# Second attention of a vision tower: softmax sums from a column of ones beside the values, own keys of 65 columns, flights of scores interleaved

### What does this kernel compute?

```python
def attn(x, sc_token, W_qkv, W_proj, b_proj):          # x: [images, 65, 192]
    xt = concat([x, broadcast(sc_token)], axis=1)      # 65 own + 196 shared tokens
    q, k, v = split_heads(xt @ W_qkv)                  # 12 heads of 16
    attn = softmax(q @ k.T * 16 ** -0.5, axis=-1)
    out = (attn @ v)[:, :65]
    return out @ W_proj + b_proj
```

### What was edited?

Three things change. The strips of the values are filled with ones where no value lies, so that row 16 of a head's strip of the contexts is its sum; the second set of products with the tile of ones is gone, and instead the contexts are copied from PSUM to `ysum`, and one matmul with the constant `sum_of` per one or two groups spreads row 16 over its strip, which ScalarE inverts. The own keys are no longer padded from 65 to 98 columns, and the shared keys are kept once instead of once per image. In TensorE's order, the own values' projection moves from ahead of the third pair of scores to behind the fifth, in two halves, the flights are cut in a shared and an own part with a pair of scores between, and flight 2 moves ahead of the last turn of the maxima. Each exponential becomes two instructions.

```diff
@@ -110,7 +110,8 @@
     halves = p[:, None] % D1 == p[None, :] % D1
     causal = np.where(np.arange(N)[None, :] >= p[:, None], 1.0, 0.5)
     shift = p[:, None] % HP == DH
-    return np.concatenate([ident, halves, causal, shift], 1).astype(np.float32)
+    sum_of = p[:, None] == p[None, :] // HP * HP + DH
+    return np.concatenate([ident, halves, causal, shift, sum_of], 1).astype(np.float32)
 
 
 def spreads():
...
@@ -236,12 +239,14 @@
         cut[0] = 0
 
 
-        kcat = part(128, NG, IMAGES, KEYS)
-        kown = part(128, NG, IMAGES, SCH)
+        kall = part(128, NG, IMAGES * KEYS)
+
+        kown = part(128, NG, IMAGES, N)
 
         qmax = part(128, NG, T)
 
         bE = part(SCH, HEADS, 3 * T)
+        ysum = part(128, NG, T)
         binv = part(128, NG, T)
         cut[0] = 0
 
...
@@ -385,6 +391,8 @@
         EXPS_BEFORE = (0, 1, 3, 0)
 
         CONTEXT_BANKS, EXPS_BEFORE_CONTEXTS = (4, 5, 6), (5, 5, 7)
+
+        SUMS = ((7, 0, 2), (2, 2, 3))
         SPREAD_BANKS = (6, 7, 2, 3)
         GROUPS = [(i, g) for i in range(IMAGES) for g in range(NG)]
 
@@ -577,18 +585,16 @@
 
 
             wait(pool, c_full, LAYERS - 1, 4)
-            pool.memset(v[:, :, :], 0.0).then_inc(b_zero, 1)
+
+            pool.memset(v[:, :, :], 1.0).then_inc(b_zero, 1)
             wait(pool, p_add, LAYERS - 1, 4)
             pool.memset(mwide, 0.0).then_inc(b_zero, 1)
-            wait(pool, y_0, OUTS[f"f{LAYERS - 1}"], 1)
-            pool.memset(kown[:, :, :, :], 0.0).then_inc(b_zero, 1)
 
             wait(pool, l_xc, 2, 2)
             wait(pool, l_rs, 2, 1)
             pool.tensor_tensor(uT[:, :, :], xc[:, :, :], over(ln_rstd[:, :], 2), ALU.mult).then_inc(l_done.sem, 1)
-            pool.wait_ge(b_zero, 3)
             pool.wait_ge(b_kd, 2)
-            pool.tensor_scalar(kown[:, :, :, 0:N], kcat[:, :, :, SC:KEYS], shift_row, None, ALU.add).then_inc(b_zero, 1)
+            pool.tensor_scalar(kown[:, :, :, :], k_own, shift_row, None, ALU.add).then_inc(b_zero, 1)
 
             for p in range(0, E // 2, 2):
                 pool.wait_ge(r_sqr, p + 2)
@@ -775,8 +781,7 @@
 
             for g in range(NG):
                 act.wait_ge(b_sc, 1)
-                for i in range(IMAGES):
-                    act.activation(kcat[:, g, i, 0:SC], bank[:, g, 0:SC], ACT.Identity, bias=shift_row).then_inc(b_sca, 1)
+                act.activation(kall[:, g, N:KEYS], bank[:, g, 0:SC], ACT.Identity, bias=shift_row).then_inc(b_sca, 1)
             ln_block(2)
             act.wait_ge(b_zero, 1)
             act.wait_ge(b_qkv, 3)
@@ -784,18 +789,19 @@
                            ACT.Copy).then_inc(b_va, 1)
             for h, n, b in EXPS:
                 act.wait_ge(b_st, h + n)
-                act.activation(bE[:, h:h + n, :], bank[0:SCH, b:b + n, 0:3 * T], ACT.Exp).then_inc(b_ex, 1)
-
-            def inverse_sums(g, n, at):
-
-                b = CONTEXT_BANKS[g]
-                act.wait_ge(b_y, g + n)
-                act.activation(binv[:, g:g + n, :], bank[:, b:b + n, 256:256 + T], ACT.Ln).then_inc(b_ln, 1)
-                act.wait_ge(b_ln, at)
-                act.activation(binv[:, g:g + n, :], binv[:, g:g + n, :], ACT.Exp, scale=-1.0).then_inc(b_inv, n)
-
-            inverse_sums(0, 2, 1)
-            inverse_sums(2, 1, 2)
+                act.activation(bE[:, h:h + n, 0:2 * T], bank[0:SCH, b:b + n, 0:2 * T], ACT.Exp)
+                act.activation(bE[0:N, h:h + n, 2 * T:3 * T], bank[0:N, b:b + n, 2 * T:3 * T], ACT.Exp).then_inc(b_ex, 1)
+
+            for k, (b, g0, g1) in enumerate(SUMS):
+                if g0:
+                    act.wait_ge(b_y, g1)
+                    act.activation(ysum[:, 2, :], bank[:, CONTEXT_BANKS[2], 0:T], ACT.Copy).then_inc(b_ys, 1)
+                act.wait_ge(b_ss, k + 1)
+                s = bank[:, b, 0:(g1 - g0) * T].rearrange("p (g t) -> p g t", g=g1 - g0)
+                steps[0] += 1
+                act.activation(binv[:, g0:g1, :], s, ACT.Ln).then_inc(a_step, 1)
+                act.wait_ge(a_step, steps[0])
+                act.activation(binv[:, g0:g1, :], binv[:, g0:g1, :], ACT.Exp, scale=-1.0).then_inc(b_inv, 1)
             ln_block(3)
             ready(ACT.Sigmoid)
 
@@ -1106,7 +1112,7 @@
                 n = g1 - g0
                 dve.wait_ge(b_qkv, 1)
                 x = ln_rstd.rearrange("p (i n) -> p i n", i=IMAGES).unsqueeze(1).broadcast_to([128, n, IMAGES, N])
-                dve.tensor_tensor(kcat[:, g0:g1, :, SC:KEYS],
+                dve.tensor_tensor(k_own[:, g0:g1, :, :],
                                   bank[:, 4, g0 * T:g1 * T].rearrange("p (g i n) -> p g i n", g=n, i=IMAGES),
                                   x, ALU.mult).then_inc(b_kd, 1)
                 dve.wait_ge(b_qkv, 2)
@@ -1135,9 +1141,14 @@
             for k in range(9, 12):
                 largest(k)
             with_maxima(2)
-            for g in range(NG):
-                dve.wait_ge(b_inv, g + 1)
-                dve.tensor_tensor(yT[:, g, :], bank[:, CONTEXT_BANKS[g], 0:T], binv[:, g, :], ALU.mult).then_inc(b_yd, 1)
+            dve.wait_ge(b_y, 2)
+            b = CONTEXT_BANKS[0]
+            dve.tensor_copy(ysum[:, 0:2, :], bank[:, b:b + 2, 0:T]).then_inc(b_ys, 1)
+            dve.wait_ge(b_ys, 1)
+            for k, (_, g0, g1) in enumerate(SUMS):
+                dve.wait_ge(b_inv, k + 1)
+                dve.wait_ge(b_ys, k + 1)
+                dve.tensor_tensor(yT[:, g0:g1, :], ysum[:, g0:g1, :], binv[:, g0:g1, :], ALU.mult).then_inc(b_yd, 1)
             for c in range(2):
                 wait(dve, (y_0, y_1)[c], OUTS["b"], 1)
                 dve.scalar_tensor_tensor(hT[:, c, :], bank[:, c, 0:T], vecs("b_proj", c), hT[:, c, :],
@@ -1602,7 +1613,7 @@
                     pe.wait_ge(b_mx, k - 1)
                 for x in range(2):
                     r = rows_of(2 * half + x)
-                    last = mm(bank[0:N, 2 * (k % 2) + x, 0:KEYS], qs[r, g, i * N:(i + 1) * N], kcat[r, g, i, :], True, True)
+                    last = mm(bank[0:N, 2 * (k % 2) + x, 0:KEYS], qs[r, g, i * N:(i + 1) * N], kall[r, g, i * N:i * N + KEYS], True, True)
                 last.then_inc(b_s, 1)
 
             def maxima_turned(g):
@@ -1614,7 +1625,7 @@
                     last = pe.transpose(bank[:, 7, i * N:(i + 1) * N], mwide[:, g, i, :], ident[0:N, 0:N])
                 last.then_inc(b_mt, 1)
 
-            def scores_by_key(f):
+            def by_key_shared(f):
 
                 flight = FLIGHTS[f]
                 pe.wait_ge(b_qm, flight[-1][0] // HG + 1)
@@ -1623,11 +1634,15 @@
                 for j in range(2):
                     for h, b in flight:
                         r, g = rows_of(h % HG), h // HG
-                        mm(bank[0:SCH, b, j * T:(j + 1) * T], kcat[r, g, 0, j * SCH:(j + 1) * SCH], qmax[r, g, :], True, True)
+                        mm(bank[0:SCH, b, j * T:(j + 1) * T], kall[r, g, N + j * SCH:N + (j + 1) * SCH], qmax[r, g, :], True, True)
+
+            def by_key_own(f):
+
+                flight = FLIGHTS[f]
                 for i in range(IMAGES):
                     for h, b in flight:
                         r, g = rows_of(h % HG), h // HG
-                        last = mm(bank[0:SCH, b, 2 * T + i * N:2 * T + (i + 1) * N], kown[r, g, i, :],
+                        last = mm(bank[0:N, b, 2 * T + i * N:2 * T + (i + 1) * N], kown[r, g, i, :],
                                   qmax[r, g, i * N:(i + 1) * N], True, True)
                         if i:
                             last.then_inc(b_st, 1)
@@ -1636,67 +1651,82 @@
 
                 pe.wait_ge(b_ex, EXPS_BEFORE_CONTEXTS[g])
                 b = CONTEXT_BANKS[g]
-                for of_sums in range(2):
-                    at = 256 * of_sums
-                    for j in range(2):
-                        for x in range(HG):
-                            h = g * HG + x
-                            w = ones[0:SCH, 0:HP] if of_sums else vsp[:, j, h, :]
-                            mm(bank[rows_of(x), b, at:at + T], w, bE[:, h, j * T:(j + 1) * T], not (of_sums or j), False)
-                    for i in range(IMAGES):
-                        for x in range(HG):
-                            h = g * HG + x
-                            w = ones[0:N, 0:HP] if of_sums else vp[:, i, h, :]
-                            last = mm(bank[rows_of(x), b, at + i * N:at + (i + 1) * N], w,
-                                      bE[0:N, h, 2 * T + i * N:2 * T + (i + 1) * N], False, bool(of_sums) and i == IMAGES - 1)
+                for j in range(2):
+                    for x in range(HG):
+                        h = g * HG + x
+                        mm(bank[rows_of(x), b, 0:T], vsp[:, j, h, :], bE[:, h, j * T:(j + 1) * T], j == 0, False)
+                for i in range(IMAGES):
+                    for x in range(HG):
+                        h = g * HG + x
+                        last = mm(bank[rows_of(x), b, i * N:(i + 1) * N], vp[:, i, h, :],
```

(48 more changed lines are left out.)

### What did one profiled run look like?

How to read it: one execution, slowest core, us unless ns; L and a number is a source line. 1 busy time by engine, 2 the same in 40 slices (tenths; PEclk the granted TensorE clock), 3 DMA queues, 4 the chain that set the end, 5 groups by cost and what they waited for, 6 DMA issues and landing times.

```text
span 291.6 us, 7074 instructions; the slowest of 8 cores (288.3 to 291.6 us)
## 1 busy us (share of the span) xinstructions
PE 271.0 (93%) x2598; PEld 235.3 (81%) x2598; DVE 112.5 (39%) x298; ACT 101.2 (35%) x307; POOL 62.3 (21%) x82
## 2 busy tenths in 40 slices
PE   7799998999798999999899989899999878999996
PEld 7788984988498999997589849899999744898674
DVE  3236349435835212103843493423202357012321
ACT  2234136422834232213552364333213413313450
POOL 7201115121501232111421151005115020000020
PEclk9999799999979999999999997999999999558999
DMA  6999799997507099896517560609400000000000
GB/s 142 261 275 213 194 253 283 336 343 219 210 1 245 6 246 274 218 292 193 164 77 230 178 213 28 165 3 278 156 3 2 0 0 2 2 2 0 3 0 16
DMA packets 26033, 41.77 MB, mean 143 GB/s; under 512 B 11848, under 2 KB 18184, under 8 KB 26000
## 3 DMA queue, kind: packets, MB, share of 16 engines
q1 hardware_dynamic: 25856, 41.13, 48.1%
q10 hardware_dynamic: 144, 0.20, 0.2%
HBM read 41.22 MB, written 0.10 MB: 142 GB/s over the span
## 4 chain that ended last, share of the span: by engine, by line
PE 78%; DVE 10%; issue 5%; DMA 3%; ACT 2%; POOL 1%; SPq 0%; DVEq 0%; ACTq 0%; POOLq 0%
PE bank L1187 76%; DMA ring<-in_weights 3%; DVE kz L1007 2%; DVE big L956 2%; ACT big L706 1%; PE bank L1390 1%; DVE sm L972 1%; DVE big L1014 1%; DVE bias L1120 1%; DVE v L1031 1%; POOL big L551 1%; DVE mx L963 1%; DVE sm L973 0%; ACT big L701 0%; PE bank L1614 0%
## 5 line engine op out<-in xcount | busy, mean ns | idle before, releaser
L1187 PE MATMUL bank<-big,ring 128*128 128x130 f32 (+1 forms) x640 | 67.8, 280 | 0.2
L1187 PEld LDWEIGHTS bank<-big,ring 128*128 128x128 f32 (+1 forms) x640 | 60.6, 170 | 6.0 <-issue 4.0
L1187 PE MATMUL bank<-xn,ring 128*128 128x130 f32 (+1 forms) x384 | 35.2, 278 | 0.0
L1187 PEld LDWEIGHTS bank<-xn,ring 128*128 128x128 f32 (+1 forms) x384 | 33.4, 189 | 1.0
L576 POOL TENSOR_TENSOR big<-big 128x390 f32<-128x390 f32 x16 | 17.6, 1118 | 62.3 <-ACT big L767 31.8
L1187 PE MATMUL bank<-ug,ring 128*128 128x130 f32 (+1 forms) x288 | 28.7, 282 | 0.5 <-DVE ug L949 0.5
L1081 DVE TENSOR_TENSOR big<-big 128x390 f32<-128x390 f32 x16 | 12.1, 768 | 42.5 <-ACT big L767 35.7
L1187 PEld LDWEIGHTS bank<-ug,ring 128*128 128x128 f32 (+1 forms) x288 | 25.7, 189 | 2.4 <-issue 1.5
L767 ACT ACTIVATE big<-bank 128x390 f32<-128x390 f32 x32 | 13.7, 503 | 36.5 <-PE bank L1187 36.5
L1187 PE MATMUL bank<-big,v 128*128 128x130 f32 (+2 forms) x192 | 21.3, 343 | 1.4 <-DVE big L1014 1.4
L1187 PE MATMUL bank<-mean_of 128*128 128x128 f32 x112 | 19.1, 331 | 1.6 <-DVE mean_half L828 1.6
(11 more groups left out here) (191 smaller groups left out, 345.4 us busy)
## 6 DMA issues: line engine op xcount, KB each, us to landing
ring<-in_weights SPq DMA_DIRECT2D x55, 576.0 KB, 6.9
ring<-in_weights SPq DMA_DIRECT2D x16, 384.0 KB, 6.8
ring<-in_weights SPq DMA_DIRECT2D x1, 480.0 KB, 7.1
ring<-in_weights SPq DMA_DIRECT2D x1, 292.0 KB, 2.8
big<-in_patches ACTq DMA_DIRECT2D x1, 192.0 KB, 3.2
big<-in_patches SPq DMA_DIRECT2D x1, 192.0 KB, 3.0
ring<-in_weights SPq DMA_DIRECT2D x4, 48.0 KB, 5.6
ring<-in_weights SPq DMA_DIRECT2D x3, 64.0 KB, 5.4
```

The costliest lines, as they stand in the source:

```text
L1187: return pe.matmul(dst, lhs, rhs, start=start, stop=stop)
```

### How long did it take before?

| | before |
|---|---|
| time, median of 3 runs | 293.43 us (293.14 to 296.3) |
| time of the profiled execution | 293.13 us |
| its span, slowest core (core 3) | 291.6 us (288.3 to 291.6 over the cores) |
| mean granted TensorE clock, core 3 | 0.953 (0.953 to 0.970 over the cores) |
| PE busy / PEld busy | 271.0 us (93%) / 235.3 us (81%) |
| DVE / ACT / POOL busy | 112.5 / 101.2 / 62.3 us |

### What was expected?

TensorE was taken to bound the stage, busy throughout at half its clock from about 248 us. The terms -3.9 - 1.0 - 1.5 + 1.2 = -5.2 us gave 288.2 us, range 284.8 to 291.0.

### What happened to the run time?

New time over old: 1.0322, so slower.

The kernel after took 304.16 us, the median of 4 runs (302.12 to 311.82), against 293.31 us before. The ratio is 1.0322 with a 95% interval of 1.0272 to 1.0373: slower by 3.2%, where 288.2 us had been forecast. Ratios leave out executions in which the cores of one die ran over 1% longer at a lower granted clock, or which took over 1.5% more than the fastest of the same kernel.

A forecast was written before the change was run, and what follows sets the result against it.

The forecast's parts named there:

- The step that failed: Own values' projection, moved behind the fifth pair of scores, fills time in which TensorE would wait for maxima: 1.0 us gained.
- The rival: In the interleaved scores the clock falls some 8 us earlier, doubling roughly 7 us of matmuls: about 295.5 us; slower 0.04.
- a clock that does not fall: Case in which the denser scores keep the clock from falling: the time ends nearer 284.5 us.
- The flights: Flight 2, ahead of the last turn, hides partly behind the maxima; with the split flights 1.5 us gained.
- The sums and the tail: Products with ones removed, 3.9 us gained; copy, spreads and hops added, less warming matmuls and a hidden inversion, net plus 1.2 us.
- the first copy: Copy of the contexts, added for the sums: it stalls TensorE some 0.7 us.
- The narrower own keys: Own keys made narrower: they stream as many columns and give nothing.

### Why was the prediction wrong?

The change made the kernel 3.2% slower (ratio 1.0322) where 1.8% faster was forecast. The main cause is the move of the own values' projection: with that projection alone put back to its old place, ahead of the third pair of scores, and all else changed, the kernel is no slower than before (ratio 0.9918, interval 0.9875 to 0.9961; 0.997 over all ten of its executions under 300 us), and with that move alone made in the kernel before it is slower (1.0175, interval 1.0063 to 1.0288). It acts mainly through TensorE's granted clock, which fell 3.1 to 4.6 us after the first score on all cores, in place of 11.1 to 14.2 us on seven of them. A second loss came on top, a late fall of the clock in the feed-forward on the slowest core, and that one does not need the move.

**The step that failed** is the one that said that behind the fifth pair the projection fills time in which TensorE would wait, worth 1.0 us. It counted waits, and its sum took the clock as given. The wait did go: from the first score to the first turn of the maxima it is 3.83 us now against 4.53 us before (240.79 - 236.26). But the projection did not fit into waits in its new place either. With the move alone made and a core's clock at 1.00 up to the third turn, the second and third turn came 1.35 us later than on a core before (13.31 us after the first score for the third, against 11.97 us), where a gain of 1.0 us had been put down. And the projection was the only work over 128 rows among scores over 32 rows and waits. Without it TensorE was busy for 2.55 of 3.83 us there, where it had been busy for 3.37 of 4.53 us, and the granted clock fell from 1.00 to 0.50 (2.4 to 1.2 GHz) 3.1 to 4.6 us after the first score, on all eight cores; before, it fell 11.1 to 14.2 us after it on seven. From the first turn to the contexts core 6, the slowest, then took 15.95 us (238.88 to 254.83) and core 3 before 11.07 us (240.79 to 251.86). That the missing work is the cause of the early fall, and not what waits for the values, was shown with six unread matmuls of 128x128 in the projection's old place: the fall moved to 10.1 to 15.2 us on all eight cores. Whether their rows or the time that they keep TensorE busy counts was not separated. And where in the kernel with the move alone one core's clock happened to hold for 15.0 us, the stage took 24.9 us to the end of the back projection, no longer than before (25.2 to 28.3 us).

The Trainium skill, "TensorE: Matmul & The Clock Gate", section "What's actually happening", says that the clock is set by how busy TensorE has recently been, and that activity is what releases the throttle. The early fall agrees: six more matmuls ahead of it moved it back. The late fall does not show it, as TensorE was busy there in all of the time that the records count.

**The rival** that the prediction named, the clock falling some 8 us earlier in the scores, with 295.5 us, is what happened. It got 0.04 for slower, as the unlikely case. A sign of it stood in the trace before: on one core, core 2, the clock had fallen 6.6 us after the first score already, which suggests that it hung by little on the others. Its busy time by stretch in the kernel before (from the first score to the first turn, to the fall, and behind it):

```profile
core 2: us, PE busy (x) PEld busy (x) DVE busy (x) ACT busy (x) POOL busy (x), PEclk, DMA share, GB/s
233.31:237.84 4.53, 3.37 (x29) 1.69 (x29) 3.14 (x6) 0.49 (x1) 1.29 (x1) 1.00 0.00 0
237.84:239.90 2.06, 1.97 (x33) 1.34 (x33) 1.87 (x4) 0.00 (x0) 0.00 (x0) 1.00 0.00 0
239.90:250.80 10.90, 9.14 (x109) 6.85 (x103) 4.29 (x8) 3.30 (x6) 0.00 (x0) 0.50 0.01 2
```

**Its price was too low** mostly by the late fall, which the prediction did not have. On core 6 the clock went down once more in the feed-forward, 8.4 us behind the back projection, for 17.1 us, and from the back projection to the end that core took 35.6 us where the other seven took 27.6 to 28.0 us. The metric takes the slowest core, so one is enough. With six unread matmuls around the router's eight-column ones, no core fell again, and the ratio was 1.0153 in place of 1.0322. The late fall also came on one core of a traced execution with the projection in its old place, so it is a risk of its own; how often it comes with and without the move was not counted. At its other end, the range began at 284.8 us, above the 284.5 us that the prediction itself gave for a clock that does not fall.

**The flights**, cut in two with pairs of scores between and one of them moved ahead of the last turn of the maxima, were forecast to gain 1.5 us and gave nothing: with the values in their old place and the clock falling at the same point, the way from the first score to the contexts took 15.83 us, against 15.60 us before. Flight 2 went ahead of the third turn and the turn came about as much later (13.23 us after the first score, against 11.96 us).

**The sums and the tail**, the products with ones dropped for copies and spreads, were forecast to gain 3.9 - 1.2 = 2.7 us and gave 1.65 us at half clock, from the first context to the end of the back projection (11.78 us before, 10.13 us after). TensorE's busy time there fell by 2.91 us (11.78 to 8.87), but it now waits 1.26 us (10.13 - 8.87), where 0.7 us had been put down: for the first copy and again for the second, which was not counted. By the ratio the kernel gains 0.8%, or 2.4 us, with the values left in place; what is more than 1.65 us of that may be a clock that returned sooner there (on one core the tail took 8.77 us at a mean of 0.69); that was not tested.

**The narrower own keys** were put at nothing, and nothing in the runs speaks against it.

### What carries over to other kernels?

Before moving a dense piece of matmul work out of a stretch of small tiles and waits, look at the granted clock there and just behind it, on every core: if some core has fallen already, the piece may be what holds the others up. A wait of 0.7 us saved is dear if half the clock is paid for the next 8 us. Check too that the new place has the wait that the piece is to fill: here the turns came 1.35 us later even at full clock. If such a piece has to go, time the move by itself, since the rest of a change can hide its price, or here be hidden by it.

### What did the runs show of the hardware?

The late fall, in the feed-forward, came while TensorE was busy in all of the time that the records show. On core 6 of the kernel after, in pieces of 2 us around the fall at 273.4 us:

```profile
270.00:272.00 2.00, 2.00 (x15) 1.23 (x14) 0.63 (x2) 1.65 (x3) 0.00 (x0) 1.00 0.00 0
272.00:274.00 2.00, 2.00 (x15) 1.74 (x14) 0.17 (x1) 0.47 (x2) 0.00 (x0) 0.85 0.00 0
274.00:276.00 2.00, 2.00 (x13) 1.10 (x13) 1.11 (x8) 0.42 (x1) 0.00 (x0) 0.50 0.02 4
```

The work there is matmuls of 64 rows or columns and the router's matmuls of eight columns, and core 3 did the same work in the same execution without a fall. The busy share of the matmul records thus doesn't tell when the clock will hold, and whether it holds differs between cores. The Trainium skill, "Trainium Kernel Development and Optimization", section "Performance Expectations", warns that matmul busy time is a bad measure of how close a kernel is to its limit, since matmuls are pipelined; the rows agree as far as 2.00 us of 2.00 us here stood beside weight loads of 1.23 us and a clock about to be halved.

Once down, the clock mostly stayed down long, however busy TensorE was: 10.2 to 20.5 us on the eight cores before, 27.3 us on five cores of the kernel after, 30.7 us on two cores with the move alone. On other cores it came back sooner and fell again: on core 6 of the kernel after it was back from 242.7 to 246.1 us.

Which core has the late fall went with the moment at which the clock came back. In the traces without fillers around the router, five cores had it (core 6 after; three cores with six unread matmuls in the scores; one with the own values put back), and on all five the clock had come back 1.5 to 1.9 us behind the end of the back projection. On 33 cores without it the clock had come back by 1.2 us behind that end at the latest, or, on two, at 2.8 us. Two cores with the own values put back, granted 0.81 of the full clock behind the back projection, are left out. With the unread matmuls around the router, four cores came back 1.45 to 1.9 us behind that end and did not fall. No core of the two kernels with the old tail came back in that span, so they do not show whether the shorter tail, or the two unread matmuls that the change dropped ahead of the back projection, has a part in it. Why the moment matters was not tested. In two further executions of the kernel after the slowest core again stood out (301.8 and 303.5 us, at mean clocks of 0.915 and 0.910), which fits a late fall there but was not traced.
